# Three of four token groups take x times W and x times W W1 ahead of attention

### What does this kernel compute?

```python
def layer(x, adj):                       # x (8, 2048, 128), adj (8, 2048, 2048), float32
    x = x + gnn(layernorm(x), adj)
    return x + ffn(layernorm(x))

def gnn(h, adj):                         # blocks of 64 positions
    Wh = h @ W                           # 128 x 128
    e = leaky(Wh @ a, 0.2)
    scores = softmax(adj_blocks * e[..., None], axis=-1)
    out = scores @ Wh                    # within each block of 64
    y = leaky(leaky(out @ W1 + b1, 0.01) @ W2 + b2, 0.01) @ W3 + b3
    return layernorm_affine(y + out)

def ffn(x):                              # 8 experts, batch norm folded into scale and offset
    w = softmax(mean(x, axis=0) @ Wr + br)
    h = relu(bn1(x @ E1[e] + b1)); h = relu(bn2(h @ E2[e] + b2))
    return sum_e(w[e] * (h @ Eo[e] + bo[e]))
```

### Which lines change?

For groups 0, 1 and 2 the product of x with the centred W and with W W1 (two blocks of 128 columns side by side) is taken ahead of attention and copied to memory by ScalarE as `xw`. `mlp1` and `zmix` of these groups then multiply `pt` with it, four chunks each, and their `mix` matmuls and `mix` copies are left out. Group 3 keeps `mix`. W1 moves to the front of the packed weights, so that it comes with the first transfer; the product W W1 is made apart from the one with W3. The stage lists of all four engines are put in another order; before, `warm` ran 7, 1, 1 and 2 matmuls, after it 7 and 5.

```diff
-for _name, _width in (("wt", P), ("a", 1), ("bn", 5 * 2 * NE), ("w1", P), ("w3t", P), ...
+for _name, _width in (("wt", P), ("w1", P), ("a", 1), ("bn", 5 * 2 * NE), ("w3t", P), ...
+WEIGHED_FIRST = (0, 1, 2)
+MIX_PARTS = tuple(p for p, part in enumerate(PARTS) if part[0] not in WEIGHED_FIRST)
+        xw = sbs(len(WEIGHED_FIRST), "xw", [P, GB, 2 * P])
+        XW_PSUM = (Z2, Z1, Z1)
...
+                if name == "ww":
+                    pe.wait_ge(s.centre_ready, 1)
+                    pe.matmul(W_PSUM[:, 0:P], wt_c[:, :], centre[:, :], start=True, stop=True)
+                    pe.matmul(W_PSUM[:, P:2 * P], wt_c[:, :], w1, start=True, stop=True).then_inc(s.w_done, 1)
...
+                if name == "xw":
+                    g = i
+                    if g == 0:
+                        pe.wait_ge(s.w_ready, 1)
+                        pe.wait_ge(s.xt0_ready, 2)
+                    else:
+                        pe.wait_ge(xt_landed[g], 16)
+                    if g == 1:
+                        pe.wait_ge(s.w3_ready, 1)
+                        pe.wait_ge(s.b3_ready, 1)
+                    if g == 2:
+                        pe.wait_ge(s.xw_ready, 2)
+                    for b in range(GB):
+                        mm = pe.matmul(XW_PSUM[g][:, b // 2, b % 2 * 2 * P:(b % 2 + 1) * 2 * P], xt[g][:, columns(b)],
+                                       w_ready_sb[:, 0:2 * P], start=True, stop=True)
+                    mm.then_inc(s.xw_done, 1)
...
                 if name == "fdot":
                     if g < 2:
                         wait_free(pe, f"a{i}")
+                    else:
+                        pe.wait_ge(s.xw_ready, len(WEIGHED_FIRST))
...
                 if name == "mlp1":
-                    pe.wait_ge(s.mix_ready, i + 1)
-                    pe.matmul(bank("a", i)[:, cols], ww1, mix[g % 2][:, cols], start=True, stop=True).then_inc(s.mlp1_done, 1)
+                    if g in WEIGHED_FIRST:
+                        pe.wait_ge(s.xw_ready, g + 1)
+                        pe.wait_ge(s.pt_ready, i + 1)
+                        for b in range(chunks.start, chunks.stop):
+                            mm = pe.matmul(bank("a", i)[:, columns(b)], xw[g][:, b, P:2 * P], pt[g % 2][:, columns(b)],
+                                           start=True, stop=True)
+                    else:
+                        pe.wait_ge(s.mix_ready, place(i, MIX_PARTS))
+                        mm = pe.matmul(bank("a", i)[:, cols], ww1, mix[g % 2][:, cols], start=True, stop=True)
+                    mm.then_inc(s.mlp1_done, 1)
...
                 if name == "zmix":
                     for b in range(chunks.start, chunks.stop):
-                        pe.matmul(bank("z", i)[:, columns(b)], mix[g % 2][:, columns(b)], w_c, start=False, stop=False)
+                        if g in WEIGHED_FIRST:
+                            pe.matmul(bank("z", i)[:, columns(b)], pt[g % 2][:, columns(b)], xw[g][:, b, 0:P], start=False, stop=False)
+                        else:
+                            pe.matmul(bank("z", i)[:, columns(b)], mix[g % 2][:, columns(b)], w_c, start=False, stop=False)
...
                 if name == "e1_turn":
+                    pe.wait_ge(s.xw_ready, len(WEIGHED_FIRST))
...
+                if name == "w_copy":
+                    act.wait_ge(s.w_done, 1)
+                    act.activation(w_ready_sb[:, 0:2 * P], W_PSUM[:, 0:2 * P], ACT.Copy).then_inc(s.w_ready, 1)
+                if name == "xw":
+                    g = i
+                    act.wait_ge(s.xw_done, g + 1)
+                    act.activation(flat(xw[g]), flat(XW_PSUM[g]), ACT.Copy).then_inc(s.xw_ready, 1)
...
 PE_ORDER = order("""
-    warm.7 wprep x0_turn.0 x0_turn.1 fdot.0 fdot.1 ends warm.1 turn.0 turn.1 mix.0 mix.1 fdot.2 mlp1.0 mlp1.1 mlp2.0
-    mlp2.1 zmix.0 zmix.1 warm.1 zmlp.0 zmlp.1 fdot.3 turn.2 fdot.4 mix.2 e1_turn.0 e1_turn.1 mlp1.2 zmix.2 x_turn.0
-    x_turn.1 mlp2.2 warm.2 L1.0 L1.1 zmlp.2 router.0 L1.2 L2.0 ...
+    warm.7 wprep x0_turn.0 x0_turn.1 fdot.0 ww fdot.1 xw.0 turn.0 ends turn.1 mlp1.0 mlp1.1 xw.1 fdot.2 mlp2.0
+    mlp2.1 zmix.0 zmlp.0 zmix.1 zmlp.1 xw.2 warm.5 fdot.3 fdot.4 turn.2 x_turn.0 e1_turn.0 x_turn.1 e1_turn.1 mlp1.2
+    zmix.2 L1.0 mlp2.2 L1.1 router.0 zmlp.2 L2.0 L1.2 ...
 ACT_ORDER = order("""
-    wa_copy xt0.0 xt0.1 leaky.0 leaky.1 exp.0 exp.1 ends e1_abs.0 e1_abs.1 mix.0 mix.1 bn_abs leaky1.0 leaky1.1
-    leaky.2 leaky2.0 leaky2.1 exp.2 square.0 square.1 e1_fold.0 dots e1_fold.1 mix.2 eo_hi.0 e1_hi.0 e1_hi.1 e2_hi.0
-    leaky1.2 xt.0 xt.1 exp.3 leaky2.2 feat.0 feat.1 h1.0 h1.1 e2_hi.1 eo_hi.1 ex.0 ...
+    wa_copy xt0.0 xt0.1 leaky.0 w_copy leaky.1 exp.0 exp.1 xw.0 ends leaky1.0 e1_abs.0 bn_abs e1_abs.1 leaky1.1 xw.1
+    leaky.2 leaky2.0 leaky2.1 square.0 square.1 exp.2 xw.2 e1_fold.0 eo_hi.0 dots e1_fold.1 xt.0 xt.1 e1_hi.0 feat.0
+    e1_hi.1 leaky1.2 e2_hi.0 eo_hi.1 e2_hi.1 h1.0 feat.1 leaky2.2 h1.1 exp.3 ex.0 ...
```

More of the change, by code:

```diff
@@ L33 @@
 _at = 0
-for _name, _width in (("wt", P), ("a", 1), ("bn", 5 * 2 * NE), ("w1", P), ("w3t", P), ("b3", P), ("b1", 1), ("b2", 1),
+for _name, _width in (("wt", P), ("w1", P), ("a", 1), ("bn", 5 * 2 * NE), ("w3t", P), ("b3", P), ("b1", 1), ("b2", 1),
                       ("w2", P), ("lng", P), ("lnb", P), ("wr", NE), ("br", NE), ("bo", P)):
@@ L122, in __init__ @@
         self.pt_ready = new("pt_ready")
+        self.xw_done = new("xw_done")
+        self.xw_ready = new("xw_ready")
         self.mix_done = new("mix_done")
@@ L129, in __init__ @@
         self.centre_ready = new("centre_ready")
+        self.w_done = new("w_done")
+        self.w3_ready = new("w3_ready")
         self.ends_done = new("ends_done")
@@ L320, in build @@
         F = [psum(f"F{i}", [P, N]) for i in range(3)]
-        USES = ((F[0], "a0 c0 r0 a3 c3 r2"), (F[1], "z0 z2 z3 z4"), (F[2], "a1 c1 c2 r1 a4 c4 r3"), (Z2[:, 0, :], "z1 L2.0"),
-                (Z2[:, 1, :], "a2 L2.1"))
+        USES = ((F[0], "a0 c0 r0 a3 c3 r2"), (F[1], "z0 z2 z3 z4"), (F[2], "a1 c1 c2 r1 a4 c4 r3"), (Z2[:, 0, :], "w0 z1 L2.0"),
+                (Z2[:, 1, :], "w0 a2 L2.1"))
         USES = tuple((tile, uses.split()) for tile, uses in USES)
-        BANK = {use: tile for tile, uses in USES for use in uses}
+        BANK = {use: tile for tile, uses in USES for use in uses if use[0] != "w"}
         FREE = {use: last for _, uses in USES for last, use in zip(uses, uses[1:])}
@@ L361, in wait_free @@
                 engine.wait_ge(s.x1t_ready, i + 1)
+            if kind == "w":
+                engine.wait_ge(s.xw_ready, i + 1)
         def flat(t):
@@ L488, in stage @@
                     for b in range(chunks.start, chunks.stop):
-                        pe.matmul(bank("z", i)[:, columns(b)], mix[g % 2][:, columns(b)], w_c, start=False, stop=False)
+                        if g in WEIGHED_FIRST:
+                            pe.matmul(bank("z", i)[:, columns(b)], pt[g % 2][:, columns(b)], xw[g][:, b, 0:P], start=False, stop=False)
+                        else:
+                            pe.matmul(bank("z", i)[:, columns(b)], mix[g % 2][:, columns(b)], w_c, start=False, stop=False)
                 if name == "zmlp":
                     g, chunks, cols, n = spot(i)
+                    if i == 0:
+                        pe.wait_ge(s.w3_ready, 1)
                     pe.wait_ge(s.mlp2_ready, i + 1)
@@ L545, in stage @@
                     if i == 1:
-                        pe.wait_ge(s.w_ready, 1)
+                        pe.wait_ge(s.w3_ready, 1)
                         pe.wait_ge(s.b3_ready, 1)
@@ L1042, in stage @@
                     g = i
-                    if g == SPREAD_ON_POOL[0]:
+                    if place(g, SPREAD_ON_POOL) == 1:
                         pool.wait_ge(s.mask_ready, 1)
@@ L1099 @@
 PE_ORDER = order("""
-    warm.7 wprep x0_turn.0 x0_turn.1 fdot.0 fdot.1 ends warm.1 turn.0 turn.1 mix.0 mix.1 fdot.2 mlp1.0 mlp1.1 mlp2.0
-    mlp2.1 zmix.0 zmix.1 warm.1 zmlp.0 zmlp.1 fdot.3 turn.2 fdot.4 mix.2 e1_turn.0 e1_turn.1 mlp1.2 zmix.2 x_turn.0
-    x_turn.1 mlp2.2 warm.2 L1.0 L1.1 zmlp.2 router.0 L1.2 L2.0 rw_turn.0 L2.1 y_bias.0 route.0 x1_turn.0 L1.3 L1.4
-    turn.3 L2.2 mix.3 L2.3 L1.5 L1.6 L3.0 mlp1.3 zmix.3 L2.4 x_turn.2 L1.7 L2.5 L1.8 mlp2.3 router.1 L3.1 L1.9
-    zmlp.3 L2.6 L3.2 L3.3 route.1 L2.7 L1.10 L1.11 rw_turn.1 L3.4 L2.8 L3.5 L2.9 y_bias.1 L3.6 L3.7 x1_turn.1 L1.12
@@ new lines @@
+    mlp2.1 zmix.0 zmlp.0 zmix.1 zmlp.1 xw.2 warm.5 fdot.3 fdot.4 turn.2 x_turn.0 e1_turn.0 x_turn.1 e1_turn.1 mlp1.2
+    zmix.2 L1.0 mlp2.2 L1.1 router.0 zmlp.2 L2.0 L1.2 rw_turn.0 L1.3 L2.1 route.0 y_bias.0 x1_turn.0 L1.4 L1.5 L2.2
+    L2.3 turn.3 L3.0 L1.6 L3.1 L1.7 mlp1.3 L2.4 L2.5 x_turn.2 zmix.3 L1.8 mlp2.3 L1.9 router.1 L3.2 zmlp.3 L2.6 L2.7
+    route.1 L3.3 L3.4 L1.10 L1.11 rw_turn.1 L3.5 L2.8 L2.9 L3.6 L1.12 L3.7 y_bias.1 L1.13 x1_turn.1 L2.10 L2.11
+    turn.4 L1.14 x_turn.3 mix.4 L1.15 L1.16 mlp1.4 L2.12 L2.13 router.2 mlp2.4 zmix.4 L3.8 zmlp.4 L2.14 L3.9 L2.15
@@ L1110 @@
```

(32 more changed lines are left out.)

23 lines of the change are left out of this document (8 added, 15 removed).

### What does the profiler show before the change?

One profiled execution on the slowest core, in us unless ns is written; L12 is line 12 of the kernel. 1 busy time (PEld: TensorE's weight loads), 2 busy tenths in 40 slices (PEclk: granted clock), 3 DMA queues, 4 the chain that ended last, 5 costly groups with the idle time before them and its releaser, 6 DMA issues.

```text
span 117.0 us, 2052 instructions; the slowest of 8 cores (116.0 to 117.0 us)
## 1 busy us (share of the span) xinstructions
PE 108.6 (93%) x548; PEld 75.6 (65%) x548; DVE 91.1 (78%) x255; ACT 97.5 (83%) x247; POOL 87.9 (75%) x120
## 2 busy tenths in 40 slices
PE   5885999899799999999999999999999999999990
PEld 1464979775565676676767478585657666657860
DVE  4589548999899995898999929997689666579442
ACT  4256879999988799979989987979999889999920
POOL 6188886799689999688895257969944896497970
PEclk9999599999999999999999999999999999999999
DMA  3799993000000000000000020000002000002002
GB/s 49 184 267 289 310 327 125 3 0 0 0 0 0 0 0 0 6 0 3 0 3 0 10 80 6 0 0 0 0 0 90 6 0 3 0 0 90 3 0 90
DMA packets 2891, 5.68 MB, mean 49 GB/s; under 512 B 320, under 2 KB 1216, under 8 KB 2880
## 3 DMA queue, kind: packets, MB, share of 16 engines
q1 hardware_dynamic: 2880, 5.56, 15.5%
HBM read 4.51 MB, written 1.05 MB: 47 GB/s over the span
## 4 chain that ended last, share of the span: by engine, by line
PE 79%; DVE 8%; DMA 3%; ACT 3%; issue 2%; POOLq 1%; SPq 1%; DVEq 0%; ACTq 0%
PE Z L575 6%; PE Y L586 6%; PE Y L592 6%; PE Z L578 6%; PE Z L576 6%; PE Y L587 6%; PE Z L561 6%; PE Z L565 5%; PE Z L562 5%; DMA tok_in<-in_tok_dram 3%; PE F L466 3%; PE Z L447 3%; PE F L494 3%; PE F L489 3%; PE F L477 2%; PE F L473 2%
## 5 line engine op out<-in xcount | busy, mean ns | idle before, releaser
L1077 POOL TENSOR_TENSOR h_lo<-h,h_hi 128x512 fp32r<-128x512 f32 x31 | 39.8, 1293 | 12.9 <-ACT h_hi L743 12.8
L935 DVE TENSOR_TENSOR h<-Z,route 128x512 f32<-128x512 f32 x32 | 21.7, 686 | 5.5 <-ACT Z L737 5.4
L737 ACT ACTIVATE Z<-Z,t_col,s_col 128x512 f32<-128x512 f32 x32 | 23.6, 752 | 0.9 <-PE Z L578 0.7
L926 DVE SCALAR_TENSOR_TENSOR h_lo<-Z,h_hi 128x512 fp32r<-128x512 f32 x32 | 21.3, 683 | 3.0 <-ACT h_hi L731 2.9
L743 ACT ACTIVATE h_hi<-h 128x512 fp32r<-128x512 f32 x32 | 19.9, 636 | 2.8 <-DVE h L935 2.5
L731 ACT ACTIVATE h_hi<-Z 128x512 fp32r<-128x512 f32 x32 | 18.9, 601 | 0.7 <-PE Z L578 0.3
L575 PE MATMUL Z<-h_hi,e_hi 128*128 128x512 f32 x32 | 15.7, 491 | 0.8 <-POOL e_lo L1081 0.8
L586 PE MATMUL Y<-h_hi,eo_hi 128*128 128x512 f32 x32 | 14.0, 437 | 0.0
L592 PE MATMUL Y<-h_lo,eo_hi 128*128 128x512 f32 x32 | 12.8, 399 | 0.0
L578 PE MATMUL Z<-h_lo,e_hi 128*128 128x512 f32 x32 | 12.7, 396 | 0.0
L587 PE MATMUL Y<-h_hi,eo_lo 128*128 128x512 f32 x32 | 12.6, 394 | 0.0
(11 more groups left out here) (180 smaller groups left out, 254.2 us busy)
## 6 DMA issues: line engine op xcount, KB each, us to landing
tok_in<-in_tok_dram SPq DMA_DIRECT2D x3, 384.0 KB, 10.2
xt<-in_xt_dram SPq DMA_DIRECT2D x3, 256.0 KB, 9.9
out_dram<-out_sb SPq DMA_DIRECT2D x3, 256.0 KB, 2.0
e1t<-in_e1t_dram SPq DMA_DIRECT2D x1, 512.0 KB, 7.5
e<-in_e_dram SPq DMA_DIRECT2D x1, 512.0 KB, 9.8
eo<-in_eo_dram SPq DMA_DIRECT2D x1, 512.0 KB, 10.9
tok_in<-in_tok_dram SPq DMA_DIRECT2D x3, 128.0 KB, 3.8
packed<-in_pack_dram SPq DMA_DIRECT2D x1, 297.0 KB, 4.3
```

The source lines that it names most:

```text
L737: act.activation(Z2[:, i % 2, :], Z2[:, i % 2, :], ACT.Relu, bias=t_col[:, 1, e:e + 1], scale=s_col[:, 1, e:e + 1]).then_inc(s.h2_relu_rea ...
L926: dve.scalar_tensor_tensor(h1_lo[d][:, :], Z1[:, i % 2, :], 0.0, h1_hi[d][:, :].bitcast(F32), ALU.max, ALU.subtract).then_inc(s.h1_lo_read ...
L935: dve.tensor_tensor(by_batch(h2[i % Q_DEPTH]), Z2[:, i % 2, :].rearrange("p (b q) -> p b q", q=C), route[g % 2][:, e, :].unsqueeze(1).broa ...
L1077: pool.tensor_tensor(h2_lo[i % DEPTH][:, :], h2[i % Q_DEPTH][:, :], h2_hi[i % DEPTH][:, :].bitcast(F32), ALU.subtract).then_inc(s.h2_lo_re ...
```

### What were the times without the change?

| what | value |
|---|---|
| median of three runs | 118.89 us |
| the profiled execution's own time | 118.82 us |
| its span, first to last instruction, slowest core | 117.0 us (cores 116.0 to 117.0) |
| TensorE busy | 108.6 us, 93% |
| ScalarE busy | 97.5 us, 83% |
| VectorE busy | 91.1 us, 78% |
| GpSimd busy | 87.9 us, 75% |
| chain that ended last | TensorE 79%, VectorE 8%, DMA 3%, ScalarE 3% |

### What was predicted before the run?

TensorE, hardly ever idle from about 16 us, was taken as the bound: the end moves only if the layer loop starts earlier or holds less TensorE work. 0.5 us from the start plus 0.9 from the mix: 1.4 less, 117.5 us (116.3 to 119.1).

### Faster or slower?

New time over old: 1.0174, so slower.

| | before | after |
|---|---|---|
| median | 118.88 us (118.64 to 119.38, 4 runs) | 121.03 us (120.86 to 121.17, 4 runs) |
| ratio, 95% interval | | 1.0174 (1.0149 to 1.0199) |
| the profiled execution's own time | 118.82 us | 120.90 us |
| span of its slowest core | 117.0 us | 119.1 us |
| median span of its eight cores | 116.7 us | 116.8 us |

What follows compares the result with a forecast made beforehand.

Steps and rivals of the forecast that it cites:

- mlp1 could start 2 to 3 us sooner: Ahead of the layer loop: without the mix matmuls (1.47 us) and two copies (0.63 us), mlp1 starts about 2 to 3 us sooner.
- z of the first group: Ahead of the layer loop: z of the first group is done perhaps 1.4 us sooner.
- The prices of the pieces: Each group's added product of 1,024 columns: about 1.8 us of TensorE, and its copy an estimated 1.05 us.
- the first product falls into idle time and costs nothing: TensorE, 8 to 12 us: the first product falls into idle time there, as TensorE worked 2.44 of 4 us.
- L1 comes 0.5 us sooner: Start of the layer loop: the first L1 comes about 0.5 us earlier, counted as 0.5 us of the gain.
- the second fold of e1 about 1 us later: ScalarE ahead of the layer loop: it ends its second fold about 1 us later than the 23.20 us of before.
- L2 comes 1 to 1.5 us sooner and one mix less in the loop gives 0.9 us: Layer loop: L2 comes about 1 to 1.5 us earlier; one mix of about 0.9 us leaves TensorE's work there.
- The strongest way to the other side: ScalarE: three wide copies delay the folding, what follows starts 1.5 us later, only 0.9 us returns: 119.5 us; slower had chance 0.17.

### Why was the prediction wrong?

**The main cause.** The change filled the idle time in which a slow start of TensorE was lost. The first product of x stands where TensorE was idle for 0.6 to 1.6 us on the eight cores, and mlp1 hangs on the second turn of the probabilities alone, where before it stood behind a copy that waited for e1 to land and for eight Abs, 1.0 to 1.7 us after the product that it copies was done. TensorE begins at its lower level, 421 or 422 ns for a matmul that later takes 275 (seen on all cores where the opening warm matmuls were left out). In the traced execution it had risen by the dots of the second part on seven cores, and on one it had not. There the second probabilities are ready for VectorE 1.40 us later than elsewhere (0.3 us of it because the core's tokens landed later), and then fall into GpSimd's sum over e1, which holds them for 0.91 us more. Nothing behind absorbs the 2.3 us: the core ends at 119.1 us instead of 116.8, and the slowest core is the time, 121.03 against 118.88 us. Every one of the four executions of the changed kernel had such a core, 6 of 32. The kernel before had one of 119.1 us or more in three of 33 executions.

With the opening warm matmuls left out, so that every core starts slowly, the median core of the kernel before lost nothing (116.6 against 116.7 us) and that of the changed kernel 1.4 us (118.2 against 116.8). One core of the kernel before ended at 119.1 us in that run, caught in GpSimd's sum too: the idle time is a reserve, and it has an end. That TensorE's slow level together with the lost reserve is the cause is shown by these medians, of one execution each. That the late cores of the ordinary executions are the slow starters is seen in four traces, of the changed kernel and of three that differ from it by a small reordering or by an earlier start of the warm matmuls: five of 32 cores have slow matmuls through the first dots, and these five, at 118.7 to 119.2 us, are the only ones above 118. The collision is shown too: with GpSimd's sum moved out of the way the VectorE pair took 0.58 us on a core with slow matmuls instead of 1.50, the turn came 0.75 us sooner, and the two slow cores ended at 118.3 and 118.6 us. Why TensorE stays low longer on one core than on another is open. Starting the warm matmuls 0.4 us sooner didn't end it (five of six executions still had such a core).

**That mlp1 could start 2 to 3 us sooner: right, and more.** It began at 10.90 us instead of 14.34 on core 1. z of the first group was said to be 1.4 us sooner, and was so by 0.8 (its last matmuls began at 17.61 instead of 18.39): the second product, 1.7 us, stands between mlp1 and mlp2. The prices of the pieces were right: a product took 1.7 to 1.9 us of TensorE at full rate (1.8 forecast) and its copy 1.00 (1.05 forecast).

**That the first product falls into idle time and costs nothing: the step that failed.** It did fit in, but idle time on one trace was taken for free time on all. The row came from the core with the most idle time between 8 and 12 us, 1.56 us, and its TensorE had reached full rate early in the first dots. The idle time was what a slow core lived on, and as the time is set by the slowest of eight, one slow core in an execution is enough.

**That L1 comes 0.5 us sooner: wrong as well.** On the median core it came 0.2 us later, 27.66 against 27.42 us. The forecast weighed ScalarE and TensorE alone, and put the second fold of e1 about 1 us later; on core 1 it began 1.85 us later, at 23.33 instead of 21.48. On VectorE the third probabilities had been moved behind the layer norm of group 0; they began at 22.41 us instead of 18.89, and the third turn of the probabilities came at 23.3 us instead of 19.8. On GpSimd the offset that the folding of e1 needs had been moved behind an addition of 1.28 us and the inverse roots of that layer norm; it began at 20.71 us instead of 18.84, and the first fold at 21.14 instead of 19.61. With the third product, its copy and five warm matmuls left out and TensorE kept busy by others, the third turn stayed at 23.2 to 24.3 us, the fold waited for GpSimd's offset on all eight cores, and L1 came at 27.5 to 28.5 (that kernel took 124.55 us, for the most part because group 2's mix, put back into the loop, waited there for `pt`). So leaving the product out gave nothing, as these stages hold the loop as late. It isn't shown that putting them back alone would win: in the changed kernel the third product's copy ends at 21.12 us on core 1 and the offset at 21.05, so the fold has two reasons to begin where it does. Which of the moved stages holds the loop most wasn't tried.

**That L2 comes 1 to 1.5 us sooner and one mix less in the loop gives 0.9 us: given back.** L2 began 0.5 us sooner on the median core (31.14 against 31.68). On core 0 it began 0.50 us sooner; one L1 of 0.66 us, which had stood ahead of it, stands behind it now, so that with the mix about 0.7 us should be left at the end (an estimate from these rows). That core ended 0.2 us later. The rest is in the waits of TensorE after 31 us, first in the kernel after and then in the one before, both on core 0:

```profile
PE Z L608 <- DVE h_lo L980: 0.5, 2, 0.3
PE F L574 <- DVE rw L956: 0.5, 1, 0.5
PE F L586 <- ACT y_bias L750: 0.3, 1, 0.3
```

```profile
PE Z L575 <- POOL e_lo L1081: 0.8, 1, 0.8
PE F L466 <- DVE pt L830: 0.2, 1, 0.2
```

The wait of 0.8 us stood ahead of L2 and is gone. What remains is 0.2 us before and 1.3 us after, 0.8 of it for what comes from the router: the loop starts its expert work sooner, and the router's weights (`rw`) come later, at 32.89 us instead of 31.69. In ScalarE's new list the exponentials of group 2, 1.31 us, stand directly ahead of the router's own. This is read from the two traces; no run takes these waits away alone.

**The strongest way to the other side** was told as ScalarE's wide copies delaying the folding, at 119.5 us. The folding did begin later, by 1.5 us on core 1, but that isn't what made the kernel slower: the median core ended at 116.8 us against 116.7. Putting ScalarE's Abs back ahead of the first activation won some 0.4 us on a late core and nothing on the others (120.76 us). The slower time came from a path that the forecast didn't name, and it lies 1.9 us above the range.

### What carries over to other kernels?

Idle time that one core's trace shows ahead of a critical stage may be the reserve of the other cores: before filling it, look at the same stretch on every core and over several executions, and ask what the slowest of them would do without it. Leaving out the warm matmuls, so that every core starts slowly, showed in one execution of each kernel what the reserve was worth. Where matmuls at the start are slow on one core and fast on another, read the durations of one form on each, not the clock column. An order list that is changed on all engines at once has to be followed on each of them up to the stage that starts the main loop; here stages moved on VectorE and GpSimd hold the loop as late as it was before, and leaving out one product showed it. Where two paths arrive together, taking one away wins nothing and says nothing against it.

### What did the runs show that was not expected?

- The granted clock is shown as 1.00 for the first microseconds even where matmuls take 422 instead of 275 ns; where a trace does record 0.50, the same form takes 421 ns.
- Late cores end at nearly the same time in kernels that differ: 119.1 or 119.2 us in the kernel before without its warm matmuls, in the changed kernel, and with its weight products moved. The collision evens them out: VectorE pairs that began at 10.73, 11.13 and 11.22 us, GpSimd's sum having begun at 11.01 to 11.06, ended at 12.47 to 12.77.
- Idle time of 4.2 us ahead of the loop cost more than the wait itself: the matmuls behind it ran at a mean granted clock of 0.60 between 24 and 28 us on one core, and L1 came at 28.6 to 31.2 us instead of 27.5 to 28.5 with a busy TensorE.
- With nothing changed but the place of one GpSimd instruction, pairs of neighbouring cores ran at a granted clock of 0.83 to 0.86 in each of six executions (128.6 to 130.3 us). No other kernel of this study showed that, and it isn't explained.
